# DLRM tower on one core: ScalarE copies the projected rows out of PSUM into T, VectorE scales them in T

## Chip, core and metric

One core of a Trainium2 chip runs the whole kernel. The metric is the device time of one execution in microseconds (us); the figure before the change is the median of three timed executions. Next to it stands one profiled execution, from which all rows below come.

## What is computed

For 512 samples the kernel gathers 26 embedding rows of 64 values each, projects them to 128 values with a layer norm, combines the 26 rows into 32 (`Wsi`), puts a second layer norm over the 32 and forms all pairwise dot products with the dense row. Then a linear layer, a layer norm and a small MLP follow. Cut to what matters here:

```python
y = layer_norm(jnp.einsum('bnd,ed->bne', sparse_t, Ws), gs, bs)
y = jnp.einsum('bne,pn->bep', y, Wsi)
y = layer_norm(y, gsi, bsi)            # over the 32 values of p
T = jnp.concatenate([x[:, None, :], jnp.swapaxes(y, 1, 2)], axis=1)
Z = jnp.einsum('bnd,bmd->bnm', T, T)
out = layer_norm(Z[:, TRIL_I, TRIL_J] @ Wl.T, gl, bl)
```

## The kernel before

The 512 samples are four groups of 128, and a group is four blocks of 32 samples, so there are 16 blocks, numbered m = 0 to 15 (the last one is `end` = 15 in the code). Data move in quads: a quad is four tiles of 128 gathered rows, 26 quads in all. The constant parts are folded so that both inner layer norms need only a division by a standard deviation.

The way of a quad: GpSimd gathers it by 4 indirect DMAs (L380); TensorE transposes it (`transposes`, L424); ScalarE copies the transpose to SBUF (`embT_copy`, L757); TensorE multiplies it with a fixed matrix (`spread_products`, L434); VectorE forms the squared norm (`u_sums`, L1071 to L1077); ScalarE takes the root (`u_spread`, L762); VectorE takes the reciprocal and scales the rows in place (`scale_rows`, L1082, L1085); TensorE combines them (`combine`, L451).

The way of a block m: ScalarE copies the combined rows (`c_copy`, L767); TensorE projects them into the two PSUM banks PY[0] and PY[1] (`project`, L467, L472); ScalarE squares both banks into SBUF (`y_square`, L772); VectorE sums the squares (`y_sums`, L1091); ScalarE takes the root (`y_spread`, L777); VectorE takes the reciprocal (L1095) and multiplies both banks, each of 128x512 values, into the tile T (`normalise`, L1100); TensorE forms the dot products of each half (`gram_products`, L487, into the one PSUM bank PZ); ScalarE copies them out (`gram_copy`, L783). T holds four blocks in SBUF, 64 slots of 67 values, of which a block's multiplication fills the first 64 values; the slots of block m are those of block m - 4. The other three columns of T are set by ScalarE (`x_columns`, L788) and a memset.

PY has no second buffer. `project` of block m therefore waits at L461 until both multiplications of block m - 1 are through:

```python
pe.wait_ge(cs_ready, m + 1)
wait_if_any(pe, T_ready, 2 * m)
```

After each group the products are regrouped (`stack` by SP's DMAs; for the last group GpSimd L405 and L408, VectorE L1120 and ScalarE L855 copy them), merged by VectorE (L1110, L1113), and go through the linear layer (`flat_layer`, L503, L507), its layer norm (L1125 to L1134, L801), a transpose (L513), a ScalarE scaling (`z_scaled`, L808) and the MLP (L529 to L563).

What sets the order: each engine runs its instructions strictly in the order of its own list, and semaphores tie the lists together. Up to tick 150 each list is made from a tick and a lag for each step; for the end of the work each engine has a list written out by hand (TensorE from L660, ScalarE from L920, VectorE after its loop). On ScalarE `y_square(m)` is the last step of its tick; what comes behind it is the next tick's or the hand list's next step, such as `u_spread`, `gram_copy`, `x_sums_copy` (L795), `embT_copy` or `y_spread`. GpSimd's gathers wait only for old transposes.

Of the kernel before, what the change touches and what calls it, by code (L numbers as in the profile page):

```python
# [7 lines left out]
ACT = mybir.ActivationFunctionType  # L8
# [11 lines left out]
PR = 32  # L20
# [11 lines left out]
QS = 16  # L32
QUARTERS = GROUP // QS
BLOCKS = QUARTERS // 2
# [84 lines left out]
def wait_if_any(eng, semaphore, value):  # L119

    if value > 0:
        eng.wait_ge(semaphore, value)


def dlrm_tower(nc, t):
    ctx = ExitStack()
    with ctx:
        def sb(name, shape, dt=F32):
            return ctx.enter_context(nc.sbuf_tensor(name, shape, dt))

        def pb(name, shape):
            return ctx.enter_context(nc.psum_tensor(name, shape, F32))

        def sem(name):
            return ctx.enter_context(nc.semaphore(name))
# [18 lines left out]
        T = sb("T", [P, GROUP // 2, ITEMS])  # L154
# [72 lines left out]
        PY = [pb(f"py{i}", [P, QS, PR]) for i in range(2)]  # L227
# [22 lines left out]
        z_done = sem("z_done")  # L250
# [19 lines left out]
        y_sd_ready = sem("y_sd_ready")  # L270
        xcol_ready = sem("xcol_ready")
        gram_ready = sem("gram_ready")
        f_sd_ready = sem("f_sd_ready")
        zT_ready = sem("zT_ready")
        h1_ready = sem("h1_ready")
# [28 lines left out]
        T_ready = sem("T_ready")  # L304
# [17 lines left out]
        def folded(g, a, r, columns):  # L322

            at = PR * (a % 2) + KC * r
            of = gram[PR * a:PR * a + PR, g % 2, at:at + KC, columns]
            row, k, column = of.ap
            return bass.AP(of.tensor, of.offset, [row, (NB * (PR - KC - 2 * KC * r), 2), k, column])

        def layer1(g, m):
            return PF[:, P * m:P * m + P] if g < NG - 1 else [*TU, *(c[:, :, :].rearrange("p b c -> p (b c)") for c in PC)][m][:, 0:P]  # L330
# [9 lines left out]
        @block.sync  # L340
        def _(sp):
            sp.dma_start(index_parts[:, :], t["index_parts"]).then_inc(l_ids, 16)
            sp.dma_start(proj_w[:, :], t["proj_w"]).then_inc(l_proj, 16)
            sp.dma_start(bias9[:, 0:E], t["bs"].partition_broadcast(P)).then_inc(l_nine, 16)
            sp.dma_start(sel9[:, :, :], t["sel9"]).then_inc(l_nine, 16)
            sp.wait_ge(gathered[0], 32)
            for dst, src in ((wl, "wl"), (wlx, "wlx"), (gb, "gb"), (sel, "sel"), (gbsi, "gbsi"), (mask, "mask"),
                             (glbl, "glbl"), (w1, "w1"), (b1, "b1"), (w2, "w2"), (b2, "b2"), (w3, "w3")):
                sp.dma_start(dst[tuple(slice(None) for _ in dst.shape)], t[src]).then_inc(l_late, 16)

            def stack(g, samples):

                sp.wait_ge(gram_ready, g * QUARTERS + samples.stop // SLOTS)
                wait_if_any(sp, f_done, g - 1)
                for a in range(4):
                    for r in range(4):
                        sp.dma_start(z[g % 2][PR * r:PR * r + PR, :, a, :, samples], folded(g, a, r, samples)).then_inc(stacked[g % 2], 16)

            for g in range(NG - 1):
                stack(g, slice(0, NB))  # L360

            sp.wait_ge(y_ready, NG)
            sp.dma_start(t["out"].rearrange("b one -> one b"), y_row[:, :]).then_inc(stored, 16)
            sp.wait_ge(stored, 16)

        @block.gpsimd
        def _(pool):
# [35 lines left out]
            for a in range(4):  # L403
                for r in range(4):
                    pool.tensor_copy(z[last % 2][PR * r:PR * r + PR, :, a, :, 0:EARLY], folded(last, a, r, slice(0, EARLY)))  # L405
            pool.wait_ge(gram_ready, NG * QUARTERS)
            for a, r in POOL_PARTS:
                i = pool.tensor_copy(z[last % 2][PR * r:PR * r + PR, :, a, :, EARLY:], folded(last, a, r, slice(EARLY, NB)))  # L408
# [3 lines left out]
        def _(pe):  # L412
# [44 lines left out]
            def project(m):  # L457

                pe.wait_ge(cs_ready, m + 1)

                wait_if_any(pe, T_ready, 2 * m)  # L461
                if m == 0:
                    pe.wait_ge(bias_ready, 1)
                    pe.wait_ge(wg_ready, 1)
                for half in range(2):
                    at = slice(D * half, D * half + D)
                    pe.matmul(PY[half][:, :, :].rearrange("p b c -> p (b c)"), bias_l[at, :],  # L467
                              bias_r[at, :, :].rearrange("p b c -> p (b c)"),
                              start=True, stop=False, skip_group_check=True)
                for half in range(2):  # L470
                    at = slice(D * half, D * half + D)
                    mm = pe.matmul(PY[half][:, :, :].rearrange("p b c -> p (b c)"), wg[at, :],  # L472
                                   cs[at, m % 2, :, :].rearrange("p b c -> p (b c)"),
                                   start=False, stop=True, skip_group_check=True)
                mm.then_inc(y_done, 1)
# [132 lines left out]
            for tick in range(START, END):  # L608
# [4 lines left out]
                for m in blocks_at(tick, 2):  # L613
                    project(m)
# [50 lines left out]
            gram_products(end - 5, 0)  # L665
            spread_products(QUADS - 5)
            project(end - 4)
            z_transposes(last - 2)
            transposes(QUADS - 4)
# [13 lines left out]
            spread_products(QUADS - 3)  # L683
            combine(STEPS - 9)
            project(end - 3)
            mlp2(last - 2)
            transposes(QUADS - 2)
# [53 lines left out]
        def _(act):  # L741
# [27 lines left out]
            def y_square(m):  # L769
                act.wait_ge(y_done, m + 1)  # L770
                for half in range(2):
                    act.activation(ysq[:, half, :, :], PY[half][:, :, :], ACT.Square,  # L772
                                   scale=float(PR) ** -0.5).then_inc(ysq_ready, 1)

            def y_spread(m):
                act.wait_ge(y_ms_ready, 2 * m + 2)
                act.activation(y_sd[:, m % 2, :, :], y_ms[:, m % 2, :, :], ACT.Sqrt, bias=eps[:, :]).then_inc(y_sd_ready, 1)  # L777
# [98 lines left out]
            for tick in range(START, END):  # L876
# [40 lines left out]
                for m in blocks_at(tick, 1):  # L917
                    y_square(m)
# [3 lines left out]
            u_spread(QUADS - 6)  # L922
            z_scaled(last - 2)
            y_square(end - 4)
            gram_copy(end - 5, 1)
            y_spread(end - 4)
# [7 lines left out]
            u_spread(QUADS - 3)  # L934
            h1_relu(last - 2)
            y_square(end - 3)
            y_spread(end - 3)
            embT_copy(QUADS - 2)
# [37 lines left out]
        def _(dve):  # L976
# [116 lines left out]
            def normalise(m):  # L1093
                dve.wait_ge(y_sd_ready, m + 1)
                dve.reciprocal(y_r[:, m % 2, :, :], y_sd[:, m % 2, :, :]).then_inc(y_r_ready, 1)  # L1095
                dve.wait_ge(y_r_ready, m + 1)
                at = QS * (m % BLOCKS)
                for half in range(2):
                    to = T[:, at + QS // 2 * half:at + QS // 2 * (half + 1), 0:2 * PR].rearrange("p b (s c) -> p b s c", s=2)
                    dve.tensor_tensor(to, PY[half][:, :, :].rearrange("p (b s) c -> p b s c", s=2),  # L1100
                                      y_r[:, m % 2, half, :].rearrange("p (b s) -> p b s", s=2).unsqueeze(3)
                                      .to_broadcast([P, QS // 2, 2, PR]), ALU.mult).then_inc(T_ready, 1)

# [43 lines left out]
            for tick in range(START, END):  # L1147
# [38 lines left out]
                for m in blocks_at(tick, 2):  # L1186
                    normalise(m)
# [3 lines left out]
            u_sums(QUADS - 5)  # L1191
            y_sums(end - 4)
            normalise(end - 4)
            scale_rows(QUADS - 5)
            first_layer_sums(1)
# [5 lines left out]
            y_sums(end - 3)  # L1201
            linear_features(last - 1, 1)
            normalise(end - 3)
            u_sums(QUADS - 2)
            scale_rows(QUADS - 2)
# [94 lines left out]
```

## Time and profile before

| | |
|---|---|
| median of 3 executions | 181.22 us (181.13 to 181.53) |
| profiled execution, its own time | 182.46 us |
| its span, first to last instruction | 180.7 us |
| mean granted TensorE clock in it | 0.97 |

The span leaves out 1.76 us around the instructions. Busy time of an engine is not its share of the critical path: an engine's wait matters only where something later waits for it. In rows of the timeline the columns are start (us), duration (us), engine, line, operation, output <- input, shape, count, and in brackets the idle time of the engine ahead of it with what ended it.

### The profile page before, as it was taken

Reading aid. Unit: us, or ns where it says so; the run is one execution under the profiler, and the core shown is the slowest. Engines: PE = TensorE matmul, PEld = TensorE weight load, DVE = VectorE, ACT = ScalarE, POOL = GpSimd, SP = SyncE. Lnnn points to the kernel's source line nnn. Section 1 sums busy time; section 2 is a strip of 40 time slices with the busy share of each in tenths; the row PEclk is TensorE's granted clock in tenths of the full one; section 3 lists DMA queues with packets and bytes.
Section 4 is the critical chain, followed back from the end, with each engine's and each line's share of the span. In section 5 each row is a group of like instructions: output and inputs, shape, how many; then the busy total and the mean of one; then the engine's idle time right before and its main releaser. Section 6 shows DMA issues by size and latency. Waiting matters only on the chain.

```text
span 180.7 us, 3314 instructions
## 1 busy us (share of the span) xinstructions
PE 148.6 (82%) x1189; PEld 102.0 (56%) x1189; DVE 120.2 (67%) x325; ACT 79.5 (44%) x221; POOL 109.1 (60%) x139
## 2 busy tenths in 40 slices
PE   0217669598779998599998979999999999789894
PEld 0107436335646575456566768665978565485683
DVE  0700399993985468859778698895689799857300
ACT  3100320526774454454346546532637634651251
POOL 1877877777777777777777777777775003620000
PEclk9999957999999999799999999999999999999999
DMA  5569411111111112321111232111113200000000
GB/s 174 167 242 371 146 22 22 31 27 29 23 30 29 26 29 51 80 62 29 25 29 30 40 80 73 32 29 23 31 29 78 53 15 0 2 4 0 0 0 0
DMA packets 9730, 9.76 MB, mean 54 GB/s; under 512 B 3666, under 2 KB 7378, under 8 KB 9459
## 3 DMA queue, kind: packets, MB, share of 16 engines
q0 software_dynamic: 3328, 3.41, 10.5%
q1 hardware_dynamic: 5954, 5.18, 9.1%
q10 hardware_dynamic: 432, 0.97, 1.7%
q8 instruction: 9, 0.15, 0.3%
q14 instruction: 7, 0.05, 0.1%
HBM read 7.98 MB, written 0.00 MB: 44 GB/s over the span
## 4 chain that ended last, share of the span: by engine, by line
PE 44%; POOL 20%; DVE 19%; issue 8%; ACT 4%; DMA 3%; ACTq 0%
POOL emb L380 19%; PE pz L487 8%; PE pf L503 6%; PE pc L451 5%; PE py L472 4%; DVE y_ms L1091 4%; PE tu L434 4%; PE pf L522 3%; DVE T L1100 3%; PE py L503 2%; PE pf L529 2%; PE tu L424 2%; DMA index_parts<-index_parts_dram 2%; PE py L467 2%; PE pf L507 1%
## 5 line engine op out<-in xcount | busy, mean ns | idle before, releaser
L380 POOL DMA_INDIRECT emb<-tables_dram,rows_at x104 | 100.9, 971 | 31.6 <-issue 31.3
L451 PE MATMUL pc<-wbd,emb 128*128 128x192 f32 (+4 forms) x128 | 27.9, 326 | 2.1 <-DVE emb L1085 2.0
L451 PEld LDWEIGHTS pc<-wbd,emb 128*128 128x128 f32 x128 | 19.5, 194 | 17.1 <-issue 12.9
L487 PE MATMUL pz<-T 128*64 128x67 f32 x512 | 22.6, 230 | 6.7 <-DVE T L1100 5.6
L487 PEld LDWEIGHTS pz<-T 128*64 128x64 f32 x512 | 18.1, 138 | 14.7 <-DVE T L1100 7.5
L1091 DVE TENSOR_REDUCE y_ms<-ysq 128x16 f32<-128x512 f32 x32 | 20.4, 679 | 6.8 <-ACT ysq L772 6.7
L757 ACT ACTIVATE embT<-tu 128x256 f32<-128x256 f32 x26 | 9.8, 379 | 30.4 <-PE tu L424 30.1
L424 PE MATMUL tu<-proj_w,emb 128*128 128x128 f32 x52 | 12.5, 303 | 11.0 <-DMA emb<-tables_dram,rows_at 11.0
L1100 DVE TENSOR_TENSOR T<-py,y_r 128x512 f32<-128x512 f32 x32 | 20.7, 688 | 0.6
L772 ACT ACTIVATE ysq<-py 128x512 f32<-128x512 f32 x32 | 17.3, 593 | 5.6 <-PE py L472 5.5
L1071 DVE TENSOR_TENSOR prod<-tu,emb 128x256 f32<-128x256 f32 x26 | 10.8, 417 | 11.9 <-PE tu L434 11.8
L434 PE MATMUL tu<-mbd,embT 128*128 128x128 f32 x104 | 17.7, 295 | 0.5 <-ACT embT L757 0.5
L783 ACT ACTIVATE gram<-pz 128x268 f32<-128x268 f32 x32 | 12.4, 388 | 11.2 <-PE pz L487 10.0
L472 PE MATMUL py<-cs,wg 64*128 64x512 f32 x64 | 17.0, 610 | 0.0
L434 PEld LDWEIGHTS tu<-mbd,embT 128*128 128x128 f32 x104 | 15.0, 202 | 1.2 <-ACT embT L757 0.7
L424 PEld LDWEIGHTS tu<-proj_w,emb 128*128 128x128 f32 x52 | 6.7, 147 | 15.5 <-DMA emb<-tables_dram,rows_at 12.9
L405 POOL COPY z<-gram 32x128 f32<-32x128 f32 x16 | 4.6, 289 | 13.6 <-ACT gram L783 13.0
L503 PE MATMUL pf<-wl,zm 128*128 128x512 f32 x24 | 11.8, 601 | 0.0
L1085 DVE TENSOR_TENSOR emb<-emb,u_r 128x256 f32<-128x256 f32 x26 | 11.1, 425 | 0.9
L1074 DVE TENSOR_REDUCE u_sum<-prod 128x4 f32<-128x256 f32 x26 | 10.9, 420 | 0.9
L767 ACT ACTIVATE cs<-pc 128x512 f32<-128x512 f32 x16 | 9.5, 593 | 3.1 <-PE pc L451 3.1
L762 ACT ACTIVATE u_sd<-u_ms 128x4 f32<-128x4 f32 x26 | 5.3, 205 | 9.9 <-DVE u_ms L1077 9.4
(142 smaller groups left out, 203.1 us busy)
## 6 DMA issues: line engine op xcount, KB each, us to landing
emb<-tables_dram,rows_at POOLq DMA_INDIRECT x104, 2.5
z<-gram SPq DMA_DIRECT2D x48, 32.0 KB
w<-w_dram SPq DMA_DIRECT2D x1, 1280.0 KB
wl<-wl_dram SPq DMA_DIRECT2D x1, 1024.0 KB
denseT<-denseT_dram ACTq DMA_DIRECT2D x1, 512.0 KB, 5.5
w<-w_dram SPq DMA_DIRECT2D x1, 512.0 KB
comb_w<-comb_w_dram ACTq DMA_DIRECT2D x1, 311.0 KB, 3.4
sel<-sel_dram SPq DMA_DIRECT2D x1, 240.0 KB, 5.6
```

The source lines that it names most:

```text
L380: pool.indirect_dma_start(emb[:, 2 * pair + half, :], None, t["tables"], bass.IndirectOffsetOnAxis(ap=rows_at[:, 2 * g + half, j:j + 1], a ...
L424: mm = pe.transpose(TU[i % NTU][:, P * half:P * half + P], emb[:, 4 * i + 2 * half:4 * i + 2 * half + 2, :].rearrange("p t d -> p (t d)"), ...
L434: mm = pe.matmul(TU[i % NTU][:, QUAD + P * half:QUAD + P * half + P], embT[:, i % 2, P * half:P * half + P], mbd[:, :], start=True, stop=True)
L451: mm = pe.matmul(PC[m % NPC][:, :, :].rearrange("p b c -> p (b c)")[:, col:col + n], of, wbd[:, :, :].rearrange("p b c -> p (b c)")[:, at: ...
L472: mm = pe.matmul(PY[half][:, :, :].rearrange("p b c -> p (b c)"), wg[at, :], cs[at, m % 2, :, :].rearrange("p b c -> p (b c)"), start=Fals ...
L487: mm = pe.matmul(PZ[2 * PR * h:2 * PR * h + 2 * PR, ITEMS * b:ITEMS * (b + 1)], of[:, 0:2 * PR], of, start=True, stop=True)
L503: pe.matmul(f_bank(g)[:, :], zm[g % 2][:, k, :, :].rearrange("p a b -> p (a b)"), wl[:, k, :], start=(k == 0), stop=False)
L772: act.activation(ysq[:, half, :, :], PY[half][:, :, :], ACT.Square, scale=float(PR) ** -0.5).then_inc(ysq_ready, 1)
L783: act.activation(gram[:, g % 2, :, SLOTS * q:SLOTS * (q + 1)], PZv, ACT.Copy).then_inc(gram_ready, 1)
L1085: dve.tensor_tensor(rows, rows, u_r[:, i % 2, :].unsqueeze(2).to_broadcast([P, 4, D]), ALU.mult).then_inc(scaled, 1)
L1091: dve.tensor_reduce(y_ms[:, m % 2, half, :], ysq[:, half, :, :], AX_X, ALU.add).then_inc(y_ms_ready, 1)
L1100: dve.tensor_tensor(to, PY[half][:, :, :].rearrange("p (b s) c -> p b s c", s=2), y_r[:, m % 2, half, :].rearrange("p (b s) -> p b s", s=2 ...
```

## The change

ScalarE, after it has squared both banks of block m, copies both banks as they are into T's slots of the block, and counts each copy on a new semaphore `y_taken`. Ahead of these copies it waits until the dot products of block m - 4 (`z_done`) are through. `project` waits for the copies of block m - 1 in place of its multiplications. VectorE's multiplication waits for the copy of its half and then reads T and writes T in place, where it read PSUM. No list of steps is changed.

```diff
+        y_taken = sem("y_taken")
...
+        def slots(m, half):
+            at = QS // 2 * (2 * (m % BLOCKS) + half)
+            return T[:, at:at + QS // 2, 0:2 * PR].rearrange("p b (s c) -> p b s c", s=2)
...
-                wait_if_any(pe, T_ready, 2 * m)
+                wait_if_any(pe, y_taken, 2 * m)
...
                 for half in range(2):
                     act.activation(ysq[:, half, :, :], PY[half][:, :, :], ACT.Square,
                                    scale=float(PR) ** -0.5).then_inc(ysq_ready, 1)
+                wait_if_any(act, z_done, 2 * m - 2 * BLOCKS + 2)
+                for half in range(2):
+                    act.activation(slots(m, half), PY[half][:, :, :].rearrange("p (b s) c -> p b s c", s=2),
+                                   ACT.Copy).then_inc(y_taken, 1)
...
                 for half in range(2):
-                    to = T[:, at + QS // 2 * half:at + QS // 2 * (half + 1), 0:2 * PR].rearrange("p b (s c) -> p b s c", s=2)
-                    dve.tensor_tensor(to, PY[half][:, :, :].rearrange("p (b s) c -> p b s c", s=2),
+                    dve.wait_ge(y_taken, 2 * m + half + 1)
+                    to = slots(m, half)
+                    dve.tensor_tensor(to, to,
                                       y_r[:, m % 2, half, :].rearrange("p (b s) -> p b s", s=2).unsqueeze(3)
                                       .to_broadcast([P, QS // 2, 2, PR]), ALU.mult).then_inc(T_ready, 1)
```

## Rows read from the trace of the kernel before

**Rows 1.** The page: busy time of each engine, and the gathers' group.

```profile
PE 148.6 (82%) x1189; PEld 102.0 (56%) x1189; DVE 120.2 (67%) x325; ACT 79.5 (44%) x221; POOL 109.1 (60%) x139
L380 POOL DMA_INDIRECT emb<-tables_dram,rows_at x104 | 100.9, 971 | 31.6 <-issue 31.3
```

**Rows 2.** Timeline, TensorE at 140 us: the projection of block 13.

```profile
139.64 0.82 PE L451 MATMUL pc<-wbd,emb 128*128 128x192 f32 x4
140.70 0.39 PE L467 MATMUL py<-bias_r,bias_l 64*128 64x512 bf16 x2 [0.25 <-DVE T L1100]
```

**Rows 3.** Groups by line and form: count, busy us, mean ns, idle before.

```profile
L772 ACT ACTIVATE ysq<-py 128x512 f32<-128x512 f32 x32 | 17.3, 593 | 5.6 <-PE py L472 5.5
L767 ACT ACTIVATE cs<-pc 128x512 f32<-128x512 f32 x16 | 9.5, 593 | 3.1 <-PE pc L451 3.1
L829 ACT ACTIVATE wl<-wl,gg 128x512 f32<-128x512 f32 x4 | 2.9, 716 | 0.0
L1100 DVE TENSOR_TENSOR T<-py,y_r 128x512 f32<-128x512 f32 x32 | 20.7, 688 | 0.6
L1085 DVE TENSOR_TENSOR emb<-emb,u_r 128x256 f32<-128x256 f32 x26 | 11.1, 425 | 0.9
L1071 DVE TENSOR_TENSOR prod<-tu,emb 128x256 f32<-128x256 f32 x26 | 10.8, 417 | 11.9 <-PE tu L434 11.8
```

**Rows 4.** Timeline, 69 to 75 us, block 4.

```profile
68.98 1.09 ACT L772 ACTIVATE ysq<-py 128x512 f32<-128x512 f32 x2 [0.79 <-PE py L472]
...
70.42 0.39 ACT L757 ACTIVATE embT<-tu 128x256 f32<-128x256 f32 x1
...
70.89 0.68 PE L434 MATMUL tu<-mbd,embT 128*128 128x128 f32 x4
...
72.09 0.41 DVE L1071 TENSOR_TENSOR prod<-tu,emb 128x256 f32<-128x256 f32 x1
...
74.20 1.16 PE L487 MATMUL pz<-T 128*64 128x67 f32 x16 [2.63 <-DVE T L1100]
```

**Rows 5.** Timeline, 78 to 82 us, block 5.

```profile
78.99 0.21 ACT L762 ACTIVATE u_sd<-u_ms 128x4 f32<-128x4 f32 x1
...
79.85 0.17 DVE L1082 RECIPROCAL u_r<-u_sd 128x4 f32<-128x4 f32 x1
...
81.52 0.69 PE L487 MATMUL pz<-T 128*64 128x67 f32 x16 [0.33 <-DVE T L1100]
```

**Rows 6.** Timeline, 94 to 97 us, block 7.

```profile
94.02 0.20 ACT L762 ACTIVATE u_sd<-u_ms 128x4 f32<-128x4 f32 x1
...
95.08 0.17 DVE L1082 RECIPROCAL u_r<-u_sd 128x4 f32<-128x4 f32 x1
...
96.76 0.69 PE L487 MATMUL pz<-T 128*64 128x67 f32 x16 [0.40 <-DVE T L1100]
```

**Rows 7.** Timeline, 142 to 161 us, blocks 13 to 15.

```profile
141.99 1.08 ACT L772 ACTIVATE ysq<-py 128x512 f32<-128x512 f32 x2 [0.20 <-PE py L472]
...
143.93 0.32 ACT L777 ACTIVATE y_sd<-y_ms,eps 128x32 f32<-128x32 f32 x1 [0.23 <-DVE y_ms L1091]
...
153.25 0.70 DVE L1125 BATCH_NORM_STATS2 f_bn<-pf 128x6 f32<-128x512 f32 x1 [0.19 <-PE pf L507]
...
156.63 0.32 ACT L777 ACTIVATE y_sd<-y_ms,eps 128x32 f32<-128x32 f32 x1 [0.76 <-DVE y_ms L1091]
...
158.12 0.69 PE L487 MATMUL pz<-T 128*64 128x67 f32 x16 [0.77 <-DVE T L1100]
...
158.86 0.39 ACT L783 ACTIVATE gram<-pz 128x268 f32<-128x268 f32 x1 [0.57 <-PE pz L487]
```

**Rows 8.** One line each: GpSimd's copies at 151.7 to 156.9 us, VectorE's late copies.

```profile
L405 POOL COPY z<-gram x16: 281/290/294, 151.7 to 156.6; 32x128 f32<-32x128 f32 x16
...
L1120 DVE COPY z<-gram x7: 215/220/320, 160.5 to 162.2; 32x128 f32<-32x128 f32 x7
```

**Rows 9.** Busy time by stretch: PE, PEld, DVE, ACT, POOL, granted clock, DMA share, GB/s.

```profile
74.20:77.60 3.40, 3.40 (x24) 1.91 (x24) 1.98 (x6) 0.78 (x3) 2.48 (x4) 0.50 0.35 76
```

## The prediction

> **What bounds the kernel now.** I read the page's busy times first, then the waits of TensorE, then the timeline around each of the 16 blocks. TensorE is busy for 82% of the span, ScalarE for 44% [rows 1]. The gathers run without a stop, 104 of them at 0.97 us and 0.30 us of issue between two, and their last ends at 138.7 us of the 180.7; after 54 us TensorE is behind them and no longer waits for them. So from 54 us on the time is TensorE's list, and the few places at which it stands still for VectorE or ScalarE. Each engine is in order: a step that TensorE doesn't wait for now can still become late, if a queue grows ahead of it.
>
> **What the change can give.** It lets a projection start before the multiplications of the block ahead. Over the whole trace TensorE's matmuls stood still for that in one place alone, 0.25 us at 140.70 [rows 2]: at the other 14 projections the list had brought enough other matmuls in between. The combine before it ends at 140.46, so with the earlier release the projection starts there plus some issue time: **-0.2 us**. More can't be had from this wait, since the list of TensorE stays as it is.
>
> **What VectorE's multiplication costs.** It reads T in place of PSUM. The nearest rows are the two of 256 values: 425 ns with both inputs in SBUF, in place, and 417 ns with one from PSUM [rows 3]. That is 8 ns more at half the size; doubled it would be 16 ns, and 0.5 us over 32 of them if all lay on the path. The fixed part is more likely than the part per value, and few lie on the path: I take 0, with 0 to +0.5 us kept. Its new wait for the copy costs nothing: the root of the same block stands behind the copies in ScalarE's list, and the multiplication already waits for the root.
>
> **What the copies cost.** 32 activations of 128x512. The nearest row is ScalarE's copy of one PSUM bank to SBUF, 593 ns, and the square is the same [rows 3]. Above it stands the scaling of 128x512 in SBUF at 716 ns; T is written in runs of 64 values, which lies nearer to the first. Two squares in a row take 1.09 us, not 1.19 [rows 4], so one more costs 0.50 us of the queue and the pair of copies **1.0 us** per block (1.0 to 1.2). ScalarE goes from 79.5 to about 98 us busy, still only 54%. The wait for z_done costs nothing: it asks for the products of block m - 4, which were done three blocks earlier. So the question is only what stands directly behind the squares in ScalarE's list, and whether someone waits for it. The sums of squares don't: they are released by the squares, which come first. I went through the 16 blocks.
>
> Blocks 0 to 3 lie before 63 us. Some roots come up to 1.0 us later there, but TensorE waits for a gather at 54.3 us, or has dense matmuls and copies with larger gaps: 0.
>
> **Block 4** [rows 4]. Behind the squares (end 70.07) stand the copy of x sums and the copy of the transpose (70.42 to 70.81), and TensorE's products of this transpose start at 70.89, with no slack. With the copies the transposed rows land at 71.81, the products run from 71.86 to 72.54, and VectorE's multiplication with them, 72.09 now, starts at about 72.57. VectorE is without a gap from there to the multiplication of T, for which TensorE stands idle until 74.20: **+0.48 us**.
>
> **Block 5** [rows 5]. The root of a quad's norm (78.99, behind the squares) moves by 1.0 to 79.99 and ends at 80.20. VectorE would take it at 79.85, now at 80.23; the multiplication of T follows in VectorE's list and TensorE waits for it at 81.52: **+0.38 us**.
>
> **Block 7** [rows 6]. The same pattern: the root at 94.02 moves to 95.02 and ends at 95.22, VectorE's reciprocal goes from 95.08 to 95.26, TensorE waits at 96.76: **+0.18 us**.
>
> Blocks 6, 8, 9, 11 and 12 have a gap of ScalarE of 1 us or more behind the squares, or work there that nobody waits for; in block 10 VectorE gets 0.4 us later but then idles 1.85 us for the linear layer. 0 each.
>
> **The end, blocks 13 to 15** [rows 7]. ScalarE's hand list is dense here. Block 13: squares end at 143.07, copies at 144.08; then the copy of dot products, the copy of x sums and the root, now 143.93, at 144.72 (+0.8). T follows 0.8 us later, 145.47 to 146.15 for its first half, and TensorE's dot products at 145.64 start at 146.2: +0.56. VectorE stays 0.8 behind into block 14, whose root goes from 151.00 to 151.85 and whose multiplication ends at 153.9; the statistics of the linear layer, now 153.25, then start at 153.9: +0.65. Block 15: squares 155.15 to 156.23, copies to 157.24, then the copy of dot products and the root at 157.5 in place of 156.63, and TensorE's products at 158.98 in place of 158.12: +0.86. The three scalings of the group before (L808) stand ahead of the next copy of dot products, which goes from 158.86 to about 159.8: **+0.95 us** by then, and from there the chain is unbroken to the end (late copies, merge, linear layer, norm, MLP).
>
> **Sum.** 0.48 + 0.38 + 0.18 - 0.2 + 0.95 = **+1.8 us**. The profiled execution took 182.46 us (span 180.7 and 1.76 around it), so the same one would take 184.3; the median of the runs is 1.24 us below the profiled one, and with it the forecast is 181.22 + 1.8 = **183.0 us**, 1.0% slower. A measurement here tells about 0.2% (0.36 us) from no change.
>
> **GpSimd's copies, bounded.** In the stretch 151.7 to 156.9 us GpSimd copies z out of SBUF, 16 times 290 ns [rows 8], and the multiplication of block 14 falls into it, from now on with two inputs in SBUF. What two engines do to each other there isn't shown by a like pair: all 26 scalings of emb, with two SBUF inputs, beside gathers, took 424 to 427 ns. The one pair of readers that overlaps, VectorE's late copies beside GpSimd's last ones, shows up to 320 ns in place of 220 [rows 8]. Bounds: 0, and 0.29 us of waiting for a copy in flight, twice, with the T of block 15 caught again: +0.9 us. I take 0 for the sum, since most rows say so, and keep +0.9 for the range. The Trainium skill (SBUF — State Buffer, Who interferes with whom) says that a VectorE instruction with two SBUF inputs contends with a GpSimd instruction that reads SBUF, and the second to issue waits for the other's end. By that rule the upper bound applies, as the first rival says, and the overlap of 220 and 320 ns speaks for it.
>
> **Rivals.**
> *The copies collide with GpSimd too.* My sum plus up to 0.9 us in block 14 and 15: GpSimd's copies and VectorE's multiplications (688 ns each) take turns. Nothing hides it, since VectorE had only 0.19 us of idle ahead of the statistics at 153.25 [rows 7]. Time 183.5 to 183.9 us. For it: the stretched copies; against it: the scalings beside the gathers.
> *The half-clock stretch goes away.* From 74.2 to 77.6 us the granted clock is 0.50, and TensorE is busy for all of it, right after it had stood idle for 2.63 us [rows 4, 9]. The copies push the products of block 4 from 70.89 to 71.86, into that idle, and cut it into pieces of 0.8 and 2.1 us. If the shorter idle no longer brings the clock down, 3.4 us of matmuls take 1.7: 1.7 us come back, and they are on the path, as VectorE waits for the projection in it. Then 183.0 - 1.7 = 181.3 us, no change, or a little faster if a few of the delays are absorbed too. Against it: 2.1 us in one piece are still much. The runs that weren't profiled are 1.24 us shorter, and may not have the stretch at all.
> *The delays are absorbed.* Block 4, 5 and 7 are small shifts between engines, and each might close a gap that I took for filled; what stays is the tail, partly. 181.3 to 181.9 us.
> *The early release is worth more than one wait.* If projections, in runs with no profile, wait oftener than the trace shows, the gain could outgrow what the tail loses: 180.6 to 180.8 us. It decides only if the 0.25 us of rows 2 isn't typical; nothing in the trace speaks for that.
>
> **Chances.** My forecast as summed 0.50, collision with GpSimd 0.15, clock back 0.12, absorbed 0.13, more from the release 0.10. Faster by over 0.2%: 0.10 and a little of the clock's, 0.12. Within 0.2%: most of the clock's and half of the absorbed, 0.18. Slower: 0.70. Range for 8 in 10: below, the cases at 181.0 and above that hold the clock's and the absorbed; above, the collision with 0.3 us of dearer copies: 181.0 to 184.2 us. The likeliest case alone spans 182.2 to 183.6.
>
> **What the profile after would show.** T's copies near 0.59 us, the multiplication near 688 ns. No wait of the projection for T; little wait for y_taken. In blocks 4, 5 and 7 TensorE's idle ahead of L487 reaches further than before, by about 0.5, 0.4 and 0.2 us net of what it was late already. The root of block 15 starts right behind a copy of dot products, not behind VectorE's sums, and from there all is later by about 0.9 us than at 140 us. GpSimd's copies at 290 ns and T of block 14 at 688 ns would rule out the collision; the clock row says whether the stretch stayed. I would be wrong if the copies' places behind the squares turn out to be empty in fact, if T's layout makes the copies much dearer than 0.6 us, or if the clock moves.

## The result, and the profile after

The changed kernel took 184.12 us (median of 10 runs), the kernel before, on the same chip, 181.58 us. The ratio is 1.0136 (95% interval 1.0102 to 1.0171), about +2.5 us. The profiled execution took 185.57 us with a span of 183.8, against 182.46 and 180.7 before: +3.1 us in this pair. The spread of the runs is wider than I had assumed ahead: 10 runs of the kernel before lie between 180.79 and 183.18 us, so a single profile is not a measure of a microsecond. What a kernel costs is therefore read below from timed ratios, and the traces are used for the mechanism.

The page of the changed kernel, its busy times and the groups that answer to [rows 1, 3]:

```profile
PE 149.7 (81%) x1189; PEld 102.4 (56%) x1189; DVE 120.5 (66%) x325; ACT 94.1 (51%) x253; POOL 113.0 (61%) x139
L385 POOL DMA_INDIRECT emb<-tables_dram,rows_at x104 | 103.8, 998 | 31.5 <-issue 30.6
L1110 DVE TENSOR_TENSOR T<-T,y_r 128x512 f32<-128x512 f32 x32 | 21.0, 698 | 0.6
L777 ACT ACTIVATE ysq<-py 128x512 f32<-128x512 f32 x32 | 17.3, 592 | 4.3 <-PE py L477 4.0
L781 ACT ACTIVATE T<-py 128x512 f32<-128x512 f32 x32 | 17.6, 614 | 0.0
```

ScalarE's busy time grew by 14.6 us, as 32 copies of 614 ns which overlap their neighbours should make it. But GpSimd's grew too, which had no new work: its 104 gathers took 103.8 us in place of 100.9. No step of the prediction has that. The waits of TensorE in the timeline after, all of its lines between 96 and 118 us with a gather as the releaser (before there is none after 54.3 us):

```profile
96.58 0.33 PE L429 MATMUL tu<-proj_w,emb 128*128 128x128 f32 x1 [0.47 <-DMA emb<-tables_dram,rows_at]
...
102.02 0.33 PE L429 MATMUL tu<-proj_w,emb 128*128 128x128 f32 x1 [0.44 <-DMA emb<-tables_dram,rows_at]
...
117.53 0.33 PE L429 MATMUL tu<-proj_w,emb 128*128 128x128 f32 x1 [0.43 <-DMA emb<-tables_dram,rows_at]
```

In this trace the gathers have become what the middle of the kernel waits for. These waits alone do not prove that the change brought them: two kernels below, whose blocks 0 to 12 are those of the kernel before, show waits for a gather as well (1.05 and 1.07 us, at 78.8 and 79.4 us), in profiles in which the granted clock did not fall at 74 us. So TensorE can come close behind the gathers, and a delay of theirs can reach it. Why they are longer shows at 82 us of the same timeline (VectorE and GpSimd):

```profile
81.82 1.30 DVE L1110 TENSOR_TENSOR T<-T,y_r 128x512 f32<-128x512 f32 x2
81.87 1.46 POOL L385 DMA_INDIRECT emb<-tables_dram,rows_at  x1 [0.30 <-issue]
```

A gather takes 0.94 us. This one starts 0.05 us after the first of two multiplications in T and takes 0.52 us more. The same is in the trace before, in a smaller form that I had passed over, with VectorE's scaling of emb (kernel before, 69 to 71 us):

```profile
69.44 0.42 DVE L1085 TENSOR_TENSOR emb<-emb,u_r 128x256 f32<-128x256 f32 x1
69.52 1.16 POOL L380 DMA_INDIRECT emb<-tables_dram,rows_at  x1 [0.30 <-issue]
```

Here VectorE's instruction ends 0.34 us after the gather began and the gather is 0.22 us longer. Both VectorE instructions read two operands from SBUF. The multiplication before the change read one of them from PSUM, and behind it no gather was longer (kernel before, block 4):

```profile
73.46 1.29 DVE L1100 TENSOR_TENSOR T<-py,y_r 128x512 f32<-128x512 f32 x2
73.48 0.95 POOL L380 DMA_INDIRECT emb<-tables_dram,rows_at  x1 [0.30 <-issue]
```

In that trace 13 gathers start inside a multiplication out of PSUM, with up to 0.67 us of it left, and all 13 take 0.94 or 0.95 us. So a gather that starts inside a VectorE instruction with both inputs in SBUF comes out longer, by up to what is left of that instruction. Summed over the gathers that start after 35 us, the time above 0.944 us each is 1.29 us in the trace before and 4.10 us in the trace after; 2.82 us of the 4.10 belong to eight gathers that start inside a multiplication in T. VectorE waits in return: the multiplications in T go up to 779 ns, and GpSimd's copies of z in the tail up to 736 ns (before: 694 and 294).

```profile
L410 POOL COPY z<-gram x16: 279/288/736, 154.9 to 160.5; 32x128 f32<-32x128 f32 x16
...
L1110 DVE TENSOR_TENSOR T<-T,y_r x32: 682/693/779, 39.2 to 161.0; 128x512 f32<-128x512 f32 x32
```

The steps that were forecast for ScalarE's queue are in the trace as well. Block 4 and block 5 (answering to [rows 4, 5]):

```profile
73.57 0.38 ACT L762 ACTIVATE embT<-tu 128x256 f32<-128x256 f32 x1
74.01 0.71 PE L439 MATMUL tu<-mbd,embT 128*128 128x128 f32 x4 [0.93 <-ACT embT L762]
74.25 0.41 DVE L1080 TENSOR_TENSOR prod<-tu,emb 128x256 f32<-128x256 f32 x1
...
76.42 0.69 PE L492 MATMUL pz<-T 128*64 128x67 f32 x16 [1.70 <-DVE T L1110]
...
80.63 0.22 ACT L767 ACTIVATE u_sd<-u_ms 128x4 f32<-128x4 f32 x1
...
80.89 0.18 DVE L1091 RECIPROCAL u_r<-u_sd 128x4 f32<-128x4 f32 x1 [0.27 <-ACT u_sd L767]
...
82.57 0.69 PE L492 MATMUL pz<-T 128*64 128x67 f32 x16 [0.33 <-DVE T L1110]
```

TensorE stands idle for 0.93 us before the products of the late transpose, as forecast. But VectorE's `prod` starts at 74.25, before those products end: it belongs to the quad ahead. So TensorE's 0.93 us come out of an idle that it had anyway (2.63 us in one piece before, 0.93 and 1.70 now) and nothing is lost. In block 5 VectorE waits 0.27 us for the root. The idle ahead of L492 is the 0.33 us of before, but TensorE waits longer one step earlier, for the scaling ahead of the last combine (first the kernel before, then the one after):

```profile
80.53 0.66 PE L451 MATMUL pc<-wbd,emb 128*128 128x128 f32 x4 [0.23 <-DVE emb L1085]
...
81.58 0.66 PE L456 MATMUL pc<-wbd,emb 128*128 128x128 f32 x4 [0.60 <-DVE emb L1094]
```

These 0.37 us are what was forecast for block 5. Whether they count at the end is a question for the runs below.

In the tail (answering to [rows 7]) ScalarE's queue is what was forecast:

```profile
158.40 1.10 ACT L781 ACTIVATE T<-py 128x512 f32<-128x512 f32 x2
...
159.36 0.42 ACT L792 ACTIVATE gram<-pz 128x268 f32<-128x268 f32 x1
159.67 0.32 ACT L786 ACTIVATE y_sd<-y_ms,eps 128x32 f32<-128x32 f32 x1
159.92 0.69 PE L492 MATMUL pz<-T 128*64 128x67 f32 x16 [0.87 <-ACT gram L792]
```

The root of block 15 starts right behind a copy of dot products, and TensorE waits 0.87 us for that copy. From the last pair of transposes to the last instruction of a compute engine it is 37.20 us before and 37.89 us after: +0.69 us in the tail. From the first gather to those transposes it is 136.8 us before and 139.2 us after: the other 2.4 us of this pair.

### The profile page after: what moved, and what is told of

It reads as the page before. It is cut to its first block, busy times and chain, and to the rows that moved or that the text cites. A ratio compares the mean times of both kernels' runs of the same rounds, so it can differ in the third digit from the quotient of the medians.

```text
span 183.8 us, 3362 instructions
## 1 busy us (share of the span) xinstructions
PE 149.7 (81%) x1189; PEld 102.4 (56%) x1189; DVE 120.5 (66%) x325; ACT 94.1 (51%) x253; POOL 113.0 (61%) x139
## 4 chain that ended last, share of the span: by engine, by line
POOL 41%; PE 22%; issue 15%; DVE 9%; ACT 7%; DMA 5%; ACTq 0%; DVEq 0%
POOL emb L385 41%; PE pz L492 3%; DMA emb<-tables_dram,rows_at 3%; PE pf L527 2%; PE pc L456 2%; PE py L508 2%; PE pf L508 2%; DMA index_parts<-index_parts_dram 2%; PE tu L439 2%; PE py L477 2%; DVE T L1110 2%; ACT zT L817 2%; ACT ysq L777 1%; ACT T L781 1%; PE pf L554 1%
## 5 line engine op out<-in xcount | busy, mean ns | idle before, releaser
L385 POOL DMA_INDIRECT emb<-tables_dram,rows_at x104 | 103.8, 998 | 31.5 <-issue 30.6
L492 PE MATMUL pz<-T 128*64 128x67 f32 x512 | 22.1, 227 | 6.2 <-DVE T L1110 4.0
L492 PEld LDWEIGHTS pz<-T 128*64 128x64 f32 x512 | 17.7, 136 | 14.5 <-issue 7.6
L429 PE MATMUL tu<-proj_w,emb 128*128 128x128 f32 x52 | 13.4, 312 | 12.2 <-DMA emb<-tables_dram,rows_at 12.1
L1110 DVE TENSOR_TENSOR T<-T,y_r 128x512 f32<-128x512 f32 x32 | 21.0, 698 | 0.6
L781 ACT ACTIVATE T<-py 128x512 f32<-128x512 f32 x32 | 17.6, 614 | 0.0
L477 PE MATMUL py<-cs,wg 64*128 64x512 f32 x64 | 16.3, 589 | 0.0
L410 POOL COPY z<-gram 32x128 f32<-32x128 f32 x16 | 5.8, 360 | 14.0 <-ACT gram L792 13.4
```

The source lines that it names most:

```text
L385: pool.indirect_dma_start(emb[:, 2 * pair + half, :], None, t["tables"], bass.IndirectOffsetOnAxis(ap=rows_at[:, 2 * g + half, j:j + 1], a ...
L429: mm = pe.transpose(TU[i % NTU][:, P * half:P * half + P], emb[:, 4 * i + 2 * half:4 * i + 2 * half + 2, :].rearrange("p t d -> p (t d)"), ...
L492: mm = pe.matmul(PZ[2 * PR * h:2 * PR * h + 2 * PR, ITEMS * b:ITEMS * (b + 1)], of[:, 0:2 * PR], of, start=True, stop=True)
L781: act.activation(slots(m, half), PY[half][:, :, :].rearrange("p (b s) c -> p b s c", s=2), ACT.Copy).then_inc(y_taken, 1)
L1110: dve.tensor_tensor(to, to, y_r[:, m % 2, half, :].rearrange("p (b s) -> p b s", s=2).unsqueeze(3) .to_broadcast([P, QS // 2, 2, PR]), ALU ...
```

## The experiments

Each was timed beside the kernel before on its chip. "Queue theory" is the prediction: copies hold up what stands behind them on ScalarE. "Port theory" was formed from the trace after: VectorE's second SBUF operand holds up the gathers. The gather stalls in the table are the sums described above, and the tail is the stretch from the last pair of transposes to the last instruction, both from one profile each. The tail repeats well: in the four profiles whose blocks 13 to 15 are those of the kernel before it is 37.18 to 37.20 us.

| kernel | ratio to before | 95% interval | gather stalls after 35 us | tail |
|---|---|---|---|---|
| before | 1 | | 1.29 us | 37.20 us |
| the change | 1.0136 | 1.0102 to 1.0171 | 4.10 us | 37.89 us |
| copies aside | 1.0087 | 1.0056 to 1.0118 | 0.83 us | 39.23 us |
| copies aside, blocks 0 to 12 | 1.0011 | 0.9978 to 1.0045 | 0.64 us | 37.18 us |
| copies aside, blocks 13 to 15 | 1.0039 | 1.0006 to 1.0072 | 1.29 us | 38.14 us |
| SBUF operand alone | 1.0118 | 1.0086 to 1.0150 | 3.34 us | 37.29 us |
| SBUF operand, blocks 0 to 12 | 1.0102 | 1.0063 to 1.0141 | 3.30 us | 37.18 us |
| SBUF operand, blocks 13 to 15 | 1.0007 | 0.9983 to 1.0032 | 0.94 us | 37.28 us |
| the change without blocks 13 to 15 | 1.0088 | 1.0056 to 1.0119 | 3.02 us | 37.19 us |
| the change in blocks 13 to 15 alone | 1.0033 | 1.0004 to 1.0062 | 0.86 us | 37.88 us |
| the change, old release | 1.0164 | 1.0134 to 1.0194 | 2.71 us | 38.29 us |
| the same, another chip | 1.0124 | 1.0079 to 1.0168 | 2.45 us | 38.27 us |
| the change, that other chip | 1.0166 | 1.0108 to 1.0224 | 3.10 us | 37.89 us |
| the change, copies behind the root | 1.0186 | 1.0148 to 1.0224 | 3.63 us | 38.03 us |

**Copies alone.** The copies go into a tile that nobody reads; the rest is the kernel before.

```diff
+        aside = sb("aside", [P, QS, ITEMS])
...
+                for half in range(2):
+                    act.activation(aside[:, QS // 2 * half:QS // 2 * (half + 1), 0:2 * PR].rearrange("p b (s c) -> p b s c", s=2),
+                                   PY[half][:, :, :].rearrange("p (b s) c -> p b s c", s=2), ACT.Copy)
```

> The kernel before, with the 32 copies added behind the squares, into a tile that nobody reads; VectorE still multiplies out of PSUM and the projection waits for the multiplication. The queue theory (the copies hold up what stands behind them on ScalarE) expects +1.5 to +2.3 us over the kernel before, TensorE idle at the products of block 4 and later by 0.9 to 1.0 us at 120 us. The port theory (VectorE's second SBUF input holds up the gathers) expects gathers as before, their last end at 138.7 +- 0.3 us, TensorE at 120 us later by under 1 us, and in all +0.5 to +1.0 us from the tail alone.

Measured +0.87%, 1.6 us. That is within the queue theory's numbers; the interval, 1.0 to 2.1 us, reaches down to the port theory's upper end, so it doesn't decide. In the trace the loss stands in the tail (39.23 us against 37.20) and none of it at blocks 0 to 12: from the first gather to the last transposes it is 136.2 us against 136.8. The gathers weren't held up (0.83 us in all); their last end is 137.3 us, outside the band that was written down, because the opening of the kernel went faster in this profile. Absolute instants of two profiles differ by up to a microsecond for that reason before any block has begun, so TensorE's place at 120 us decides nothing, and I compare stretches and stalls below.

**The SBUF operand alone.** No copies at all; the multiplication reads the squares, which lie in SBUF, so T and all behind it hold other numbers.

```diff
-                    dve.tensor_tensor(to, PY[half][:, :, :].rearrange("p (b s) c -> p b s c", s=2),
+                    dve.tensor_tensor(to, ysq[:, half, :, :].rearrange("p (b s) c -> p b s c", s=2),
```

> The kernel before, but the multiplication reads ysq in SBUF in place of PSUM (T gets scaled squares, so the output is of other numbers); no copies, no earlier release. The queue theory expects no change: within 0.3 us of the kernel before. The port theory expects the gathers to be held up as after the change: several of 1.2 to 1.5 us, busy time of the gathers 102.5 to 104.5 us in place of 100.9, last gather's end 1.5 to 3 us later, TensorE waiting for gathers between 90 and 125 us, GpSimd's copies of z up to 0.7 us, and +1 to +2 us in all.

Measured +1.18%, 2.1 us: nearly the whole cost of the change without one copy on ScalarE. The queue theory had no place for this. The gather's group and the pair at 47 us in its timeline:

```profile
L380 POOL DMA_INDIRECT emb<-tables_dram,rows_at x104 | 102.4, 985 | 31.5 <-issue 31.2
```

```profile
47.03 1.29 DVE L1100 TENSOR_TENSOR T<-ysq,y_r 128x512 f32<-128x512 f32 x2
47.10 1.44 POOL L380 DMA_INDIRECT emb<-tables_dram,rows_at  x1 [0.31 <-issue]
```

One operand in another memory makes a gather on another engine 1.44 us long. TensorE waits for gathers at 95 and 100 us, as expected. The gathers' busy time (102.4) and their last end (139.8, +1.1) stay a little below the bands, again with a faster opening.

**The release held back.** The changed kernel with `wait_if_any(pe, T_ready, 2 * m)` at the projection again; timed twice, the second time beside the changed kernel on the same chip.

> The changed kernel, but the projection waits for the multiplications of the block ahead again. By the prediction the earlier release is worth 0.2 us, so within 0.4 us of the changed kernel, that is +2.3 to +2.9 us over the kernel before. The rival (the release is worth more, and hides losses) expects over 3.3 us over the kernel before.

> The changed kernel once more, as the reference on this chip: +1.9 to +3.0 us over the kernel before.

> The changed kernel with the old release, beside the changed kernel on the same chip. If the release is worth the predicted 0.2 us, 0 to 0.5 us slower than that; if it is worth more in the tail, 0.5 to 1.0 us slower.

First 1.0164, a little above the change's 1.0136; then 1.0124 beside 1.0166, the other way round. The intervals overlap both times, so the release is worth nothing that this measurement can tell, and the "more than one wait" rival has no support. The traces are finer: the tail from the last transposes is 38.29 and 38.27 us with the release held, 37.89 and 37.89 with it. So it gives back 0.4 us there, too little to be told in timed runs. This isn't the wait that was forecast: with the release held TensorE waits 0.26 us at the projection of block 15, inside the tail, while the wait at the projection of block 13 is gone in both these traces too, with the old release.

**Where in the work.** The change in blocks 0 to 12 only, and in 13 to 15 only; a block without it takes the old way (no copies, multiplication out of PSUM, old wait).

```diff
+        def copied(m):
+            return m < BLOCKS * NG - 3
...
+                if not copied(m):
+                    return
                 wait_if_any(act, z_done, 2 * m - 2 * BLOCKS + 2)
...
-                    dve.tensor_tensor(to, to,
+                    dve.tensor_tensor(to, to if copied(m) else PY[half][:, :, :].rearrange("p (b s) c -> p b s c", s=2),
```

> The changed kernel, but blocks 13 to 15 take the old way: no copies, multiplication out of PSUM, old wait. The queue theory's tail term is 0.95 us, so +1.3 to +1.7 us over the kernel before; GpSimd's 16 copies of z all back at 0.28 to 0.30 us. If the port in the middle is the larger part, the slip of TensorE at 140 us stays at +2 to +2.5 us and the whole comes out at +1.7 to +2.2 us. If the tail costs nothing, it stays at +2.5 us.

> The kernel before, with the new way (copies, multiplication in T, early release) only in blocks 13 to 15. The queue theory's tail term is +0.95 us, and the stretch from the last transposes to the end grows from 37.2 to about 38.0 us; GpSimd's copies of z reach 0.6 to 0.75 us. Gather stalls as before. If the tail has next to no cost by itself, under +0.4 us.

+0.88% and +0.33%; together 1.21%, against 1.36% for the whole. So some two thirds (1.6 us, as the queue theory's total had it, but for another reason) are lost in blocks 0 to 12 and a quarter in the tail. The tail alone is 0.6 us; the interval, 0.1 to 1.1 us, doesn't exclude the forecast 0.95. Its stretch in the trace is the sharper figure: 37.88 us, +0.68. Its timeline has the forecast wait:

```profile
156.14 0.69 PE L498 MATMUL pz<-T 128*64 128x67 f32 x16 [0.89 <-ACT gram L800]
```

**The operand by place.** As the SBUF operand alone, restricted by block (`rows = ysq[:, half, :, :] if m < BLOCKS * NG - 3 else PY[half][:, :, :]`, and the reverse).

> No copies, old release; the multiplication reads ysq in SBUF in blocks 0 to 12, PSUM in blocks 13 to 15 (numbers other than the reference's). If the gathers carry the cost of the second SBUF input, this keeps nearly all of the +2.1 us of the form with all 16 blocks: +1.5 to +2.1 us, gathers held up by 2.5 to 3.5 us after 35 us, GpSimd's copies of z back at 0.28 to 0.30 us. If GpSimd's copies of z in the tail carry it, under +0.6 us.

> The counterpart: the multiplication reads ysq in SBUF in blocks 13 to 15 alone. If the gathers carry the cost, +0 to +0.4 us, gather stalls as before (1.0 to 1.5 us after 35 us). If the collision with GpSimd's copies of z carries it, +0.9 us or more. GpSimd's copies of z reach 0.6 to 0.75 us either way.

+1.02% in blocks 0 to 12, +0.07% (interval with zero in it) in the last three. VectorE's own multiplications don't explain the first: its 26 with both inputs in SBUF take 691 ns each, against 687 for 26 out of PSUM in the second kernel, 0.1 us in all. What grew is the gathers' stalls, 3.30 us against 1.29 before. GpSimd's copies of z reach 659 ns in the second kernel, and it costs nothing that can be told (its interval ends at 0.6 us, its tail is 0.08 us longer):

```profile
L405 POOL COPY z<-gram x16: 280/288/659, 150.9 to 156.5; 32x128 f32<-32x128 f32 x16
```

So the collision in the tail, which the prediction had bounded at 0.9 us, is there and next to nothing of it is seen. VectorE's multiplications grow to 784 ns at most, by 0.03 to 0.09 us each for three of them, where the bound took 0.29 us for each wait; and GpSimd, whose copies take most of the delay, stands idle for 3.7 us behind them in the trace before. The collision with the gathers, which the prediction had put at 0, is what costs.

**The copies by place.** As copies aside, in blocks 0 to 12 or 13 to 15 alone (`for half in range(2 if m < BLOCKS * NG - 3 else 0)`, and the reverse).

> The kernel before, with idle copies behind the squares (into a tile that nobody reads) in blocks 0 to 12 alone. The prediction's terms for blocks 4, 5 and 7 say +1.0 us. The absorbed rival (TensorE's slips in the middle close again) says under +0.4 us. Gather stalls as before either way.

> The kernel before, with idle copies in blocks 13 to 15 alone, multiplication out of PSUM and the old release. The tail term says +0.95 us. With the early release, in the form that has the new way in the last three blocks, +0.6 us was measured; if the release pays back a part in the tail, this one is dearer than that by 0.2 to 0.6 us.

+0.11% (interval with zero in it) in the first 13, +0.39% in the tail. That this is dearer than the change in the same blocks (+0.33%) by the expected 0.2 us can't be told from intervals of half a microsecond and more on either side; the tails can tell it: 38.14 against 37.88 us, 0.26 us dearer without the early release, and 0.94 us more than before. The forecast of +1.0 us (0.55%) for blocks 4, 5 and 7 fails: it lies above the interval. The timeline of the first shows block 4 with the same picture as after the change, without any cost:

```profile
71.17 0.71 PE L435 MATMUL tu<-mbd,embT 128*128 128x128 f32 x4 [0.97 <-ACT embT L758]
71.32 0.41 DVE L1075 TENSOR_TENSOR prod<-tu,emb 128x256 f32<-128x256 f32 x1
...
73.42 0.69 PE L488 MATMUL pz<-T 128*64 128x67 f32 x16 [1.54 <-DVE T L1104]
```

0.97 and 1.54 us of idle make 2.51, where there were 2.63 before. In block 5 the root is late and VectorE's reciprocal waits 0.28 us, but TensorE's two waits there are 0.25 and 0.33 us, as before (0.23 and 0.33). The projection of block 13, which waited 0.25 us for T before, waits no more, and the slips that were left (0.1 us at block 7, 0.3 us at block 11) are made up by 140 us.

**The copies behind the root.** The changed kernel with the four lines of the copies moved to the end of `y_spread`.

> The changed kernel with ScalarE's copies behind the root of the block in place of ahead of it. The queue theory says that the place is what costs: roots and transposed rows go back to their times, but the multiplication of T waits up to 1 us for the copies, so it is within 0.6 us of the changed kernel; VectorE shows waits for the copies. The port theory says that the gathers stay held up, 2.5 to 4.5 us in all after 35 us, wherever the copies stand, so it doesn't fall under +1.5 us over the kernel before.

+1.86%, dearer than the change if anything (the intervals overlap), gather stalls 3.63 us. Moving the copies doesn't touch the operand, and the cost stays. In its waits (us in all, times, longest) VectorE's multiplication waits for the copies 8 times, and TensorE's products still wait for the transposed rows:

```profile
PE tu L439 <- ACT embT L762: 1.4, 3, 0.5
DVE T L1110 <- ACT T L785: 1.6, 8, 0.2
```

## Why the prediction came out as it did

The forecast was 183.0 us against 181.22, +1.8 us or 1.0%; measured +1.36%, some 2.5 us, inside the range. That the sum came near is in part luck: two of its terms were wrong in opposite directions, 1.0 us that isn't there and 1.8 us that was put at 0.

*The early release, -0.2 us.* A few tenths, as forecast, but at another place. The wait at 140.70 is gone from the trace, but it is gone as well in both traces with the old release, so that term isn't shown. What the release does give back is 0.4 us in the tail, at the projection of block 15, and this only against a tail that the copies have made longer. In timed runs nothing can be told of its worth, as expected at this size.

*VectorE's multiplication, 0 to +0.5 us of its own.* 698 ns in place of 688 [rows 3]: 0.3 us over 32. Right as a duration, and beside the point: what it costs others is the larger thing.

*The size of the copies.* 614 ns, by 21 above the nearest row (593) and far from the upper bound of 716. Right.

*Blocks 4, 5 and 7, +1.04 us.* This step failed. The late starts are there, but the cost isn't: +0.11% with copies in blocks 0 to 12, interval -0.22 to +0.45%. For block 4 I had tied VectorE's `prod` at 72.09 to the products at 70.89 [rows 4]; it belongs to the ones ahead of them,

```profile
69.29 0.61 PE L434 MATMUL tu<-mbd,embT 128*128 128x128 f32 x4
```

and TensorE's new wait falls into an idle it had. For blocks 5 and 7 the wait was read rightly but not followed on: the 0.37 us of block 5 are in the trace after and not in the one with copies in blocks 0 to 12 alone, and block 7's slip there is 0.1 us and is made up later. The "absorbed" rival described this part rightly.

*The collision with GpSimd, taken as 0.* This step failed too, and more weightily: +1.02% (1.8 us) in blocks 0 to 12. The argument was that 26 scalings of emb, with two SBUF inputs, took 424 to 427 ns beside gathers. That looks at one side only. The scaling starts first and isn't held up; the gather that comes after it is. The gather's own row was in [rows 1], mean 971 ns, and the five of 1.16 to 1.19 us behind 35 us all began 0.06 to 0.08 us behind such a scaling. What the term also needed was how far TensorE was behind the gathers, which the prediction took as enough from 54 us on; the waits at 78.8 and 79.4 us in the two kernels with unchanged blocks 0 to 12 show that this can run out. The rule of the Trainium skill that was weighed there (SBUF — State Buffer, Who interferes with whom: two SBUF inputs on VectorE contend with a GpSimd instruction that reads SBUF, whoever issues second waits) is borne out in the main: 1.44 us for a gather behind the multiplication, 779 ns for a multiplication behind a copy of z. The gathers' wait is 0.12 us shorter than the rest of the multiplication, as the last section shows. The rival built on it was placed at the copies of z, where next to nothing of it is seen.

*The tail, +0.95 us.* Right in mechanism and place. Copies in the last three blocks, with the old release, make the tail 0.94 us longer; with the change it is +0.69 us in the pair of traces and +0.33% (0.6 us) in timed runs, as the early release gives a part back.

*The half-clock stretch.* At its old place it is gone: the granted clock from 76.4 to 79.8 us is 1.00, after the idle had been cut into two. But the time didn't come back, as a like stretch stands elsewhere, from 54.8 us, after TensorE had waited 1.77 us for a gather. The windows of the kernel after (PE, PEld, DVE, ACT, POOL, clock):

```profile
54.80:58.20 3.40, 3.40 (x7) 1.92 (x7) 1.66 (x5) 0.69 (x2) 2.79 (x3) 0.51 0.19 34
76.40:79.80 3.40, 3.38 (x43) 2.07 (x43) 2.47 (x7) 1.76 (x5) 2.49 (x4) 1.00 0.33 74
```

The rival's link, that the shorter idle keeps the clock up, has no support in the other traces. With copies in blocks 0 to 12 alone the idle is cut in the same way (0.97 and 1.54 us) and the clock still falls to 0.50 from 74.2 to 77.6 us. With the SBUF operand in blocks 13 to 15 alone the idle is 2.60 us in one piece and the clock stays at 1.00 from 70 to 82 us. The changed kernel's second profile has neither stretch. So the stretch comes and goes between profiles; why is open. Over the runs of the changed kernel beside the result the mean clock lies between 0.96 and 0.98 and doesn't go with the time (183.49 us at 0.962, 184.67 at 0.98), so nothing shows that it explains the difference.

What stays open: the parts overlap. Copies alone +0.87% and operand alone +1.18% make 2.05% where the change has 1.36%. Copies by place sum to 0.50%, not 0.87%, with intervals of 0.3% each; so the share of ScalarE's queue is known only to some 0.4%. In the traces the difference between copies everywhere and copies by place stands in the tail (39.23 us against 38.14), where the former has two waits that the latter lacks, 0.52 us for the merge and 0.62 us for the T of block 14; it is one profile, and why they arise isn't known. That late gathers and late copies cover each other in the middle is argued from the traces, not shown. Shown by timed runs is that the second SBUF operand costs 1.0% in blocks 0 to 12; that it does so through the gathers rests on the traces.

## What to carry to other kernels

When an operand moves from PSUM to SBUF, count the SBUF operands of the instruction before and after, and look at what GpSimd does meanwhile, its gathers too, and at how close the engine that uses them follows. Look for a collision on both sides: the instruction that came first shows nothing, its victim does. And before a late step is given a price, check which iteration the waiting instruction belongs to; on staggered queues the neighbour in time is often of another one.

## What was not expected of the hardware

A gather of GpSimd's queue, 0.94 us by itself, grows when it starts shortly behind a VectorE instruction with both inputs in SBUF, and by a regular amount. In the changed kernel, with the multiplication of 128x512 having 0.64, 0.53, 0.42 and 0.15 us left when the gather begins (at 81.87, 122.37, 108.28 and 114.81 us), the gather takes 1.46, 1.35, 1.24 and 0.97 us: longer by what is left, less about 0.12 us. The scaling of emb at 69.44 us before the change fits the same line (0.34 left, 0.22 longer). Where a gather is already under way when the multiplication starts, it isn't longer. One pair departs from the order of starts: at 75.61 us the multiplication starts 0.03 us ahead of the gather at 75.64, and it is the multiplication that is longer (0.75 us) while the gather takes its 0.94. As the gathers run without a stop, every such piece delays all that follow: the last one ends at 141.5 us, against 138.7 before. In the chain of work that ended last, followed back from the last instruction, the gathers make up 41% in this profile and 19% in the one before. That share is no measure of the change by itself: it is 47% in the profile of the change in blocks 13 to 15 alone, whose gathers stalled for only 0.86 us.
